# Attention pipeline on one core: an overlapped first block, values issued per step, a schedule per phase, and late copies on ScalarE

**Profile.** One profiled execution on the slowest core, in us unless ns is written; L12 is line 12 of the kernel. 1 busy time (PEld: TensorE's weight loads), 2 busy tenths in 40 slices (PEclk: granted clock), 3 DMA queues, 4 the chain that ended last, 5 costly groups with the idle time before them and its releaser, 6 DMA issues.

```text
span 1369.1 us, 36780 instructions
## 1 busy us (share of the span) xinstructions
PE 1176.2 (86%) x15602; PEld 698.9 (51%) x15602; DVE 987.5 (72%) x1573; ACT 821.8 (60%) x1218; POOL 437.6 (32%) x577
## 2 busy tenths in 40 slices
PE   3268888789888887867899999999999999999986
PEld 2123334344434554535566666666666666666653
DVE  4836765759575866869578777877778777877755
ACT  2179878788786664533555556455655566555641
POOL 1203030201013443665453333333433333333410
PEclk8579999999999998988899999999999999999997
DMA  3011302021021333110021011011110110111101
GB/s 97 5 38 44 124 29 85 18 92 32 17 94 32 125 109 109 48 45 18 17 76 26 21 26 26 21 25 26 29 26 22 25 26 22 27 24 26 29 6 62
DMA packets 37330, 59.79 MB, mean 44 GB/s; under 512 B 6416, under 2 KB 12464, under 8 KB 37168
## 3 DMA queue, kind: packets, MB, share of 16 engines
q1 hardware_dynamic: 37168, 57.44, 14.4%
HBM read 22.58 MB, written 16.78 MB: 29 GB/s over the span
## 4 chain that ended last, share of the span: by engine, by line
PE 46%; DVE 5%; issue 2%; ACT 1%; POOL 1%; DVEq 0%; POOLq 0%; ACTq 0%
PE psum L1229 8%; PE psum L1365 7%; PE psum L1318 5%; PE psum L1249 4%; PE psum L1340 4%; PE psum L1304 4%; PE psum L1239 4%; PE psum L1391 3%; DVE ffn_neg_max L1714 2%; PE psum L1289 1%; PE psum L1326 1%; PE psum L1295 1%; ACT ffn_hn L1570 1%; PE psum L1357 1%; PE psum L1261 1%
## 5 line engine op out<-in xcount | busy, mean ns | idle before, releaser
L742 ACT ACTIVATE att_probs<-psum 128x1024 f32<-128x1024 f32 (+2 forms) x384 | 355.8, 993 | 128.9 <-PE psum L586 127.3
L1661 POOL TENSOR_TENSOR ffn_rot<-ffn_rot,ffn_rot_sin 128x512 f32<-128x512 f32 x128 | 160.3, 1274 | 385.6 <-DVE ffn_rot L1692 385.6
L630 PE MATMUL psum<-att_probs,att_v 128*32 128x256 f32 (+3 forms) x3712 | 205.4, 349 | 2.2 <-DVE att_probs L905 1.3
L586 PE MATMUL psum<-att_q_stack,att_k_parts 64*128 64x512 bf16 (+4 forms) x1280 | 143.5, 299 | 43.6 <-ACT att_probs L742 28.6
L905 DVE TENSOR_TENSOR att_probs<-att_probs,att_causal_mask 128x1024 f32<-128x1024 f32 (+1 forms) x80 | 85.0, 1066 | 87.9 <-ACT att_probs L742 87.9
L630 PEld LDWEIGHTS psum<-att_probs,att_v 128*32 128x32 f32 x3712 | 97.0, 112 | 69.3 <-issue 40.5
L586 PEld LDWEIGHTS psum<-att_q_stack,att_k_parts 64*128 64x128 bf16 x1280 | 44.3, 95 | 146.4 <-ACT att_probs L742 88.6
L1543 ACT ACTIVATE ffn_max_t<-psum 68x128 bf16<-68x128 bf16 x64 | 17.4, 273 | 152.2 <-PE psum L1277 152.0
L1550 ACT ACTIVATE ffn_probs<-psum 128x1024 f32<-128x1024 f32 x64 | 65.6, 1025 | 59.2 <-PE psum L1304 59.2
L1512 ACT ACTIVATE ffn_sq<-psum 128x512 f32<-128x512 f32 x128 | 75.3, 594 | 27.9 <-PE psum L1229 27.7
L489 POOL TENSOR_TENSOR att_probs<-att_probs,att_local_mask 128x480 f32<-128x480 f32 (+1 forms) x48 | 61.9, 1295 | 79.9 <-ACT att_probs L742 79.8
(11 more groups left out here) (217 smaller groups left out, 2497.0 us busy)
## 6 DMA issues: line engine op xcount, KB each, us to landing
ffn_v_back<-ffn_v SPq DMA_DIRECT2D x120, 130.0 KB, 2.4
att_q_stack<-q_rows SPq DMA_DIRECT2D x28, 512.0 KB, 3.6
q_rows<-att_q_high SPq DMA_DIRECT2D x21, 256.0 KB, 4.5
q_rows<-att_q_mid SPq DMA_DIRECT2D x21, 256.0 KB, 4.2
q_rows<-att_q_low SPq DMA_DIRECT2D x14, 256.0 KB, 4.2
xres<-in_hidden SPq DMA_DIRECT2D x4, 512.0 KB, 4.3
out<-ffn_qk_t SPq DMA_DIRECT2D x3, 512.0 KB, 3.2
att_q_stack<-att_q_high SPq DMA_DIRECT2D x24, 32.0 KB, 2.0
```

What stands on the lines that cost most here:

```text
L586: ins = T.matmul(psum[:, banks[i] + at:banks[i] + at + width], k_parts[rows, p % 3, j, kt * P:(kt + 1) * P], q_stack[rows, turn % 2, j, q0 ...
L630: ins = T.matmul(psum[32 * g:32 * g + V_PAD, (4 + cc) * BANK + lo - cc * BANK: (4 + cc) * BANK + hi - cc * BANK], v[:, p % 4, kt, g, shift ...
L742: act.activation(probs[:, n % E_BUFS, 2 * j:2 * j + 2, 0:width], ps2((step % 2) * 2).rearrange("p (h c) -> p h c", h=2)[:, :, 0:width], AC ...
L1661: steps.did(pool.tensor_tensor(out, out, halves(k.rot_sin[:, n % 2, :])[:, :, 1 - half, :], ALU.add), g["added"] if half else None)
```

**Old kernel.**

- time, median of 3: 1372.8 us (1368.52 to 1373.02)
- profiled execution, its own time: 1370.85 us
- its span, mean granted TensorE clock: 1369.1 us, 0.944
- TensorE matmul busy: 1176.2 us (86%)
- VectorE busy: 987.5 us (72%)
- ScalarE busy: 821.8 us (60%)
- GpSimd busy: 437.6 us (32%)
- first scores start: 75.44 us
- first scores at the higher speed: about 84 us
- first projection of the second half: at about 603.5 us

**Reference program.**

```python
mod = (silu(c) @ wmod).reshape(4, 6, 1, -1)            # c is 4 x 128, wmod 128 x 768
sa, ca, ga, sb, cb, gb = (mod[:, i] for i in range(6))
h = layernorm(x) * (1 + ca) + sa
h = h + global_latent_attn(rmsnorm(h, norm1_w), ...)   # 16 heads of 8, 4 K/V heads, causal
h = h + local_gqa_attn(rmsnorm(h, norm2_w), ...)       # the same, window of 32
x = x + ga * h
h = layernorm(x) * (1 + cb) + sb
x = x + gb * ffn_ref(h, ...)
# in either attention, q and k are rotated (rope) and then normalised per head:
def rmsnorm(x, w): return x * rsqrt(mean(x * x) + 1e-6) * w
def qk_norm(x):    return x * rsqrt(mean(x * x) + 1e-6)
```

**Change tried.** The semaphores live until the end of the program and are not cleared between the halves. The condition and its weights are loaded ahead of the other constants, and other loads are issued by ScalarE's queue; the modulation and the layer norm of sequence 0 run inside the preparation block, and the weight copies move from VectorE to GpSimd. The modulated rows are transposed and projected without their row norm: q and k are normalised per head later, with the epsilon scaled by the mean square of the row, and only the values are multiplied by the row norm, by VectorE out of PSUM. TensorE issues one part of a unit's values after each of its two steps. Each phase has a tick table of its own. Half of the first gather of q is issued by ScalarE. The copies of the sums from the ninth half phase on, of the transposed heads from the fourth phase on, and the scaled rows of the last two phases are done by ScalarE.

```diff
-        s = self.stack.enter_context(self.nc.semaphore(f"{self.prefix}_{name}"))
-        self.sems.append(s)
-        return s
-
-    def clear_semaphores(self):
-        with self.nc.Block() as block:
-            @block.sync
-            def _(sp):
-                for s in self.sems:
-                    sp.sem_clear(s)
+        return self.kept.enter_context(self.nc.semaphore(f"{self.prefix}_{name}"))
...
+def inverse_root(act, c, out, in_, signal):
+    c.did(act.activation(out, in_, ACT.Ln))
+    c.settle()
+    c.did(act.activation(out, out, ACT.Exp, scale=-0.5), signal)
...
+        first_loads = [(cond[:], dram["cond"]), (keep.wmod, dram["wmod"])]
         loads = [
-            (keep.ident[:], dram["identity"]), (keep.eps[:], dram["eps"]),
-            (keep.wmod, dram["wmod"]),
+            (kv_up[:], dram["kv_up"]), (kv_down_t[:], dram["kv_down_t"]),
+            (keep.ident[:], dram["identity"]),
             (att.w_stage[0].rearrange("p (d h) -> p d h", h=HEADS), dram["g_wq"]), (att.w_stage[1], dram["l_wqkv"]),
+            (keep.norm_w[:], dram["norm_w"]),
+        ]
+        loads_too = [
+            (keep.rope_a[:], dram["rope_a"]), (keep.eps[:], dram["eps"]),
+            (keep.causal_mask[:], dram["causal_mask"]),
+            *[(keep.local_mask[:, i * SPAN_A:(i + 1) * SPAN_A], dram["local_mask"][:, 0, :]) for i in range(3)],
             (keep.w_o[0], dram["g_wo"]), (keep.w_o[1], dram["l_wo"]),
...
+                for b in range(B):
+                    pe.wait_ge(cond_rep_ready, b + 1)
+                    for i in range(2):
+                        ins = nc.tensor.matmul(psum[:, (2 * b + i) * BANK:(2 * b + i) * BANK + 3 * D], att.cond_rep[:, b],
+                                               keep.wmod[:, i * 3 * D:(i + 1) * 3 * D], start=True, stop=True)
+                    ins.then_inc(mod_in_psum, 1)
                 pe.wait_ge(loaded, 16 * len(loads))
-
+                pe.wait_ge(mod_copied, 1)
...
+                c = Chain(act, act_steps)
+                for dst, src in loads_too:
+                    act.dma_start(dst, src).then_inc(loaded_too, 16)
+                act.preload_act_table_set(ROOTS_AND_EXP)
+                act.wait_ge(cond_loaded, 16 * len(first_loads))
                 act.activation(sig[:], cond[:], ACT.Exp, scale=-1.0).then_inc(sig_ready, 1)
+                act.wait_ge(silu_ready, 1)
+                for b in range(B):
+                    act.activation(att.cond_rep[:, b], widen(keep.silu[:, b:b + 1], [P, P]), ACT.Copy).then_inc(cond_rep_ready, 1)
+                act.wait_ge(row_sq_ready, 1)
+                inverse_root(act, c, tail.row_root[:], tail.row_sq[:], row_root_ready)
...
+                dve.wait_ge(att.x_loaded[0], 16)
+                statistics_of_rows(V, c, tail, keep, 0, row_sq_ready)
                 dve.wait_ge(loaded, 16 * len(loads))
-                c.did(nc.vector.tensor_copy(keep.ident_bf[:], keep.ident[:]))
-                heads = [w[:, 0:QK_COLS].rearrange("p (d h) -> p d h", h=QK_HEADS) for w in keep.w_qkv]
-                staged = [att.w_stage[0].rearrange("p (d h) -> p d h", h=HEADS),
-                          att.w_stage[1][:, 0:QK_COLS].rearrange("p (d h) -> p d h", h=QK_HEADS)]
+                c.did(V.tensor_copy(keep.ident_bf[:], keep.ident[:]))
+                dve.wait_ge(row_root_ready, 1)
+                newton_step(dve, c, tail.rstd[:], tail.row_refine[:], tail.row_root[:], tail.row_sq[:], None)
+                c.settle()
+                normed_rows(V, c, tail, keep, h0, 0, None)
+                dve.wait_ge(mod_copied, 1)
+                scale0 = tail.mod[:].rearrange("p b (i j d) -> p b i j d", i=2, j=3)[:, 0, :, 1, :]
+                c.did(V.tensor_scalar(scale0, scale0, 1.0, None, ALU.add))
+                c.settle()
+                scaled_and_shifted(V, c, tail, h0, 0, 1, 0, None)
...
+            @block.gpsimd
+            def _(pool):
+                c = Chain(pool, pool_steps)
+                c.did(pool.memset(keep.xs[:, :, S:S + 2], 0.0))
+
+                wide = att.v[:].rearrange("p i t g c -> p (i t g) c")
+                c.did(pool.memset(wide[:, :, 0:V_AT], 0.0))
+                c.did(pool.memset(wide[:, :, V_AT + HEAD_DIM:V_AT + HEAD_DIM + 1], 1.0))
+                c.did(pool.memset(wide[:, :, V_AT + HEAD_DIM + 1:], 0.0))
+                pool.wait_ge(loaded, 16 * len(loads))
...
-LN_AT = (-14, -8, 10, 36)
-QKV_AT = (-10, -1, 25, 50, 75, 100, 125, 153)
-OUT_AT = ((23, 44, 47, 50), (70, 75, 94, 97), (100, 118, 120, 122), (144, 147, 149, 151),
-          (165, 167, 169, 176), (178, 180, 182, 184), (186, 190, 192, 194))
-POST_AT = (177, 186)
-
-RELAXED = dict(square=0, reduce=3, roots=6, scale=7, transpose=10, evacuate=11, project0=13, copy0=14, project1=16, copy1=17,
-               head_square=17, cos=18, head_reduce=20, head_roots=22, sin=21, newton=22, add=22, rotate=26, k_split=27,
-               q_transpose=29, q_hi=30, q_lo=31, k_transpose=33, k_hi=34, k_lo=34)
-FIRST = dict(square=0, reduce=0, roots=1, scale=1, transpose=2, evacuate=2, project0=3, copy0=3, project1=3, copy1=3,
-             head_square=4, cos=4, head_reduce=4, sin=5, add=5, head_roots=5, newton=5, rotate=5, k_split=5,
-             q_transpose=6, q_hi=6, q_lo=6, k_transpose=6, k_hi=6, k_lo=6)
-LAST = dict(square=0, reduce=1, roots=2, scale=3, transpose=7, evacuate=8, project0=9, copy0=9, project1=11, copy1=11,
-            head_square=11, cos=12, head_reduce=12, sin=13, add=14, head_roots=14, newton=15, rotate=16, k_split=16,
-            q_transpose=18, q_hi=19, q_lo=20, k_transpose=21, k_hi=22, k_lo=22)
-QKV_STEPS = (FIRST,) + (RELAXED,) * (len(PHASES) - 2) + (LAST,)
+LN_AT = (None, -5, 15, 26)
+QKV_AT = (-12, 2, 31, 60, 86, 107, 133, 152)
+OUT_AT = ((23, 42, 63, 68), (74, 88, 93, 97), (100, 113, 114, 123), (129, 147, 150, 151),
+          (164, 166, 173, 175), (177, 179, 183, 184), (186, 188, 192, 195))
+POST_AT = (176, 185)
+
+FIRST = dict(square=0, transpose=0, reduce=0, evacuate=1, roots=1, refine=1, project0=2, project1=2, copy0=3, scale0=3,
+             copy1=3, scale1=3, head_square=3, cos=3, head_reduce=3, head_roots=4, sin=4, add=4, newton=4, rotate=4,
+             q_transpose=5, q_hi=5, k_split=5, q_lo=6, k_transpose=6, k_hi=6, k_lo=6)
+QKV_STEPS = (FIRST,
+             dict(square=0, transpose=3, evacuate=3, reduce=4, roots=6, refine=7, project0=7, copy0=9, scale0=10,
+                  project1=11, copy1=11, scale1=11, head_square=11, cos=12, head_reduce=13, sin=14, add=16,
+                  head_roots=17, newton=17, rotate=18, k_split=20, q_transpose=24, q_hi=24, q_lo=27, k_transpose=28,
+                  k_lo=28, k_hi=29),
...
+MODULATE_AT = -10
+FIRST_GATHER_AT = -5
+SUMS_ON_ACT, HEADS_ON_ACT, ROWS_ON_ACT = 8, 3, 6
+FIRST_TICK, LAST_TICK = -12, 197
...
+    def wait_rows(engine, p, count):
+
+        if p < ROWS_ON_ACT:
+            engine.wait_ge(ht_ready, 2 * p + count)
+        else:
+            engine.wait_ge(act_rows, 2 * (p - ROWS_ON_ACT) + count)
...
-                        for j in range(2):
+                        for j in range(1 if turn == 0 else 2):
...
-                    if 0 <= n - LAG < n_units and j == STEPS - 1:
-                        values(n - LAG, 0)
-                        values(n - LAG, 1)
+                    if 0 <= n - LAG < n_units:
+                        values(n - LAG, j)
                     for p in qkv_on_pe("transpose", n):
                         share = share_of(qkv_tick(p, "transpose"), n, j, TILES)
+                        a, b = PHASES[p]
                         if share[1]:
                             wait_side_free("transpose", p)
-                            pe.wait_ge(xr_ready, p + 1)
-                        transposes(side, nrm, share, xrt_in_psum)
+                            if a == 0 and b:
+                                pe.wait_ge(h_ready, b)
+                            if a == 1:
+                                pe.wait_ge(h_added, PHASES.index((0, b)) + 1)
+                        transposes(side, h[:, b], share, ht_in_psum)
...
+                for i in range(2 * SUMS_ON_ACT, 2 * HALVES):
+                    if closes[i] + LAG == n:
+                        half, cc = divmod(i, 2)
+                        act.wait_ge(pv_done, closes[i] + 1)
+                        wait_sums_place(act, half)
+                        c.did(act.activation(o_t[:, half % 4, cc * BANK:(cc + 1) * BANK],
+                                             psum[:, (4 + cc) * BANK:(5 + cc) * BANK], ACT.Copy), act_sums)
...
-                        c.did(act.activation(v_dims[:, p % 4, tiles],
-                                             src[:, :, QK_COLS:QKV_COLS].rearrange("p t (g d) -> p t g d", g=KV_HEADS),
-                                             ACT.Copy), v_ready)
...
+                for p in qkv_due("evacuate", n):
+                    if p >= ROWS_ON_ACT:
+                        act.wait_ge(kt_in_psum, p)
```

(152 more changed lines are left out.)

115 lines of the change are left out of this document (60 added, 55 removed).

**Predicted.** The prediction took the unoverlapped chain to the first scores, PE and ACT holding each other up, and the seam as bounds: 22 + 12 + 3 = 37 us off 1372.8, about 1336 us, range 1314 to 1354.

**Effect.** The kernel now needs 4.6% less time.

The kernel after the change took 1308.5 us (median; 1306.2 to 1309.6), before 1371.7 us on the same chip: ratio 0.9544, 95% interval 0.9526 to 0.9562.

A forecast was written before the change was run, and what follows sets the result against it.

The forecast's parts named there:

- the start: Chain to the first scores at 75.44 us, overlapped by nothing: earlier rows, direct transposes, earlier rotation and two queues save about 22 us.
- the seam: Between the halves, PE waited 5.6 us behind the clearing; about 3 us of them go.
- the units: Attention units: PE and ACT hold each other up in turn; a tenth of ACT's 127.3 us wait, 12 us, is saved.
- The four terms of the forecast: At the start: rows ready earlier 9 to 10 us, direct transposing about 5, earlier rotation about 3, two gather queues about 4.
- The modulated rows of the first sequence: At the start: condition loaded first, layer norm beside modulation; rows ready at about 14 us instead of 24.06, saving 9 to 10.
- Transposing them directly: At the start: square, reduction, root and scaling drop from the chain, saving about 5 us.
- Modulation and the layer norm of the second sequence out of the way: Before rotation at 43.30 us: one moves under the projection, the other behind the key split, saving about 3 us.
- The second queue for the first gather: First gather, 63.90 to 75.44 us through one queue; two queues save about 4 us.
- a cause that gives nothing: In the units: splitting the values puts shorter work between two steps' scores; part of the 12 us term.
- The rival: More score/value changes and ScalarE behind late side work lengthen 176 units by 0.25 us each, 44 us: about 1392 us; slower 0.04.
- The other half: Second cause of the slower case: ScalarE in order behind late side work; shares its 0.25 us per unit, 44 us.

**Why the prediction was wrong in size and right in direction.**

**Main cause.** Of the 63 us, 24.5 come from the start and 27.6 from the local phases with the drain, 48 of the 192 units; the global phases give 7.1. In the local phases TensorE hardly stands behind side work of VectorE any more: its waits there fell from 31.5 to 8.5 us (behind VectorE from 23.8 to 3.1), and its granted clock rose from 0.89 to 0.99, with 134.7 in place of 140.2 us of busy time (129.8 with a unit's values issued together, as before). It takes two parts of the change together, the new placement of side work at the local end and the late copies on ScalarE. Times of the kernel after with only these two parts varied (the schedule of the local end is the tick tables of the last two phases, the places of the output products from the fourth phase on and those of the two ends):

| | late copies on VectorE | late copies on ScalarE |
|---|---|---|
| schedule of the local end as before | 1336.5 us, local part 173.4 | 1332.5 us, local part 170.5 |
| schedule of the local end as after | 1325.6 us, local part 164.0 | 1308.5 us, local part 144.9 |

(The 1325.6 us were measured on another chip than the two times above them; the kernel before took 1370.8 us there and 1371.5 on theirs.)

Alone the copies give 4.1 us and the schedule 10.9; together they give 28.0, which is the size of the 27.6 us. In the local part it is 2.9, 9.4 and 28.5 us. (For the copies alone the rest of the 4.1 us lies elsewhere: between the two profiled executions the second half differed by 4.8 us, the global phases by 2.5 the other way.) The reason is in the waits of TensorE. With the old schedule and the copies on VectorE it waits 8.4 us for copies of heads (6.8 and 1.6) and 11.7 for normalised sums; moving the copies takes away the first only (the second stays, 11.6 us), and the local part gets only 2.9 us shorter, since its idle time falls by 5.2 us but its busy time grows from 140.8 to 143.1; moving the schedule alone cuts the second to 3.7, but leaves 11.6 us behind copies of heads; with both, 1.1 and none are left.

Without these two parts the rest of the change gives 35.0 us (1336.5 against 1371.5), which its trace puts at 24.7 us in the start, 9.1 in the global phases and 3.8 at the seam, with nothing in the local part (173.4 us against 172.5). The forecast of 1336 us is about what the kernel takes without these two parts, although its 12 us for the units were meant to hold the copies too.

**The start: forecast 22 us, measured 24.5; close, in part by luck.** The four terms of the forecast gave 17.5 us, and 7.0 that it did not have brought the sum up. All this is read from the two timelines; no run put a part of the start back. The modulated rows of the first sequence are ready at 16.29 us, not at the forecast 14, from 24.02: 7.7 us in place of 9 to 10. Transposing them directly, without row norm, saves 3.6 (from rows ready to the first projection 8.7 before, 5.1 after), not 5. Modulation and the layer norm of the second sequence out of the way save 4.1 (projection to rotation 10.6 and 6.5), not 3. The second queue for the first gather saves 2.1 (11.5 and 9.4), not 4: ScalarE's queue issues its first one at 44.34 us, 2.8 after the other's, since the copy of k's terms stands before it in ScalarE's order. The 7.0 us that were not forecast lie between the start of the rotation and the first gather (20.6 and 13.6). Some 3 of them go with GpSimd: before, it scaled, shifted and squared the second sequence's rows beside VectorE's rotation, and VectorE's instructions were longer for it (the timeline before):

```profile
43.48 3.18 POOL L1029 TENSOR_TENSOR xs<-xs,tail_space 128x1024 f32<-128x1024 f32 x1 [38.20 <-DVE xs L1054]
...
46.73 2.00 POOL L1031 TENSOR_TENSOR xs<-xs,tail_space 128x1024 f32<-128x1024 f32 x1
47.05 1.77 DVE L950 TENSOR_SCALAR att_mean_sq<-att_mean_sq 128x160 f32<-128x160 f32 x1
48.75 3.25 DVE L955 TENSOR_TENSOR att_rot<-att_qk,att_rope_a 128x640 f32<-128x640 f32 x2
...
48.87 2.44 POOL L504 TENSOR_TENSOR tail_space<-xs 128x1024 f32<-128x1024 f32 x1
```

After, with GpSimd idle (the timeline after; the first line is another operation on the same tile):

```profile
31.66 0.32 DVE L1044 SCALAR_TENSOR_TENSOR att_mean_sq<-att_mean_sq,att_eps_row 128x160 f32<-128x160 f32 x1
31.91 1.55 DVE L1051 TENSOR_TENSOR att_rot<-att_qk,att_rope_a 128x640 f32<-128x640 f32 x2
```

The two halves of the sine product take 1.55 us in place of 3.25. The Trainium skill's page "SBUF — State Buffer", section "Who interferes with whom", says that a VectorE instruction with two SBUF inputs contends with a GpSimd instruction that reads SBUF. The two lengths of the sine product, whose inputs both lie in SBUF, agree. The other 4 go with the transposes of q: before, the second half of them had to wait until the first transposes of k's split terms were done, and they ran from 57.0 to 62.8 us; after, all eight run from 38.5 to 40.4.

**The units, from the first scores to the last residual sum: forecast 12 us, measured 34.7 (7.1 in the global and 27.6 in the local phases); this is the step that failed.** The term was a tenth of ScalarE's wait for scores over the whole attention, and the argument for it came from a stretch of the global phases (100 to 150 us) in which TensorE and ScalarE were both nearly full. The new placement of side work had no term, although it is one of the two parts that together gave the 27.6 us in the local phases. The wait was there to be split by stage: 62.5 of the 127.3 us fell after 426.7 us, in half the length of the global part, and 11.4 more belonged to the start. The longest of these waits, 8.7 us, had nothing to do with two busy engines holding each other up: TensorE stood in order behind a side product, as it did for 23.8 us in all in that part. The 62.5 us went to 28.8. The forecast also named a cause that gives nothing: with a unit's values issued together again, the kernel took 1309.2 us, within 0.7 us of the change. And the late copies, only 28 instructions of 0.6 to 0.7 us, had a share in that one term of 12 us, when their worth was set by what stands behind them: 17.1 us with the new schedule, 4.1 with the schedule of the local end as before.

**The seam, where TensorE waited behind the clearing of the semaphores: forecast 3 us, measured 0.4; wrong.** The clearing is gone, but GpSimd is then the last (the timeline after):

```profile
541.19 2.34 POOL L1126 TENSOR_TENSOR tail_space<-tail_space 128x1024 f32<-128x1024 f32 x1
543.83 1.16 SPq L1276 DMA_DIRECT2D ffn_probs<-in_f_band  x2
```

GpSimd's last product ends at 543.53, the residual sum already at 539.95; before, GpSimd ended at 598.08, VectorE at 599.15, and the clearing kept all engines to 603.48. With the late copies put back on VectorE the attention ended later, GpSimd ended only 0.2 us after the residual sum, and the gap was 0.5 us (556.24 to 556.78). So the clearing cost some 4 us, and work that it had hidden took most of them back.

**The rival.** More changes between score and value products were to cost 0.25 us in each unit, 44 us, slower. With those changes and without them the kernel takes the same, 1308.5 and 1309.2 us. TensorE's busy time in the global phases does grow, from 299.3 to 322.2 us, or 0.16 us in each unit, but the stretch does not (342.1 and 344.2 us). The other half, ScalarE held up by late side work, did not outweigh the gain: with the 28 copies moved back to VectorE the kernel was 17.1 us slower. The forecast counted 176 units; there are 192.

**In order behind a wait.** The Trainium skill's page "TensorE: Matmul & The Clock Gate", section "Step-by-step: what each phase is for", says that matmuls stay in program order and only weight loads are pulled ahead. On the order of the matmuls the trace before agrees: for 7.67 us a transpose waited for its bank, and a unit's scores behind it waited too, though ScalarE had been through with its last exponential since 516.74 us.

Left open: which part of the new tables and of the shorter norm gives the 7.1 us of the global phases (with one shared table for all phases the kernel took 1349.7 us, but that run had a wait of its own there), and the 3.0 us by which the second half was shorter. Its instructions are the same in all eight kernels traced, and it took from 762.3 to 767.1 us in them, so that these 3.0 us are not shown to come from the change.

**What to carry to other kernels.**

Split a wait by stage before taking a share of it as the gain: here half of ScalarE's wait lay in the third of the attention where no engine was full, and over half of it could be had. A copy that frees a buffer for an in-order engine is worth what stands behind the next user of that buffer, not its own 0.6 us; look for it in the timeline at the longest waits, and ask what else VectorE has in front of it. Try moving the work and the schedule together before judging either: here each alone left one of the two waits standing.

**What the runs showed of the hardware that was not expected.**

A copy of 128 x 512 f32 from PSUM took 0.69 us on VectorE and 0.59 us on ScalarE. After a pause of TensorE of 7.67 us the granted clock was 0.50 for the next 5.6 us, and 0.66 us of transposes took 1.12; the pause cost its length, and by an estimate from these numbers up to 2.8 us more, if all work of those 5.6 us would have run at the higher level.
